# Moving the k' copy and z to ScalarE, the normalised output ahead of the residual tail, and spreading the gathers in an adaLN transformer block

**Trace summary.** How to read it: one execution, slowest core, us unless ns; L and a number is a source line. 1 busy time by engine, 2 the same in 40 slices (tenths; PEclk the granted TensorE clock), 3 DMA queues, 4 the chain that set the end, 5 groups by cost and what they waited for, 6 DMA issues and landing times.

```text
span 1827.7 us, 40716 instructions
## 1 busy us (share of the span) xinstructions
PE 1583.6 (87%) x15384; PEld 1147.1 (63%) x15384; DVE 1293.8 (71%) x3451; ACT 573.5 (31%) x1058; POOL 769.2 (42%) x991
## 2 busy tenths in 40 slices
PE   3399998899899999999998998999989998899345
PEld 1176775676566766676676766677656775677233
DVE  6578887775887578866878678876777778765421
ACT  2322342333414323233423323233423333242121
POOL 3445445524453443544454343633354243632210
PEclk8699998988979898899989899799988999889556
DMA  6001011100110010100111001100111001100000
GB/s 189 26 7 36 19 42 17 41 12 20 39 34 18 18 46 10 33 25 19 42 16 36 18 17 36 36 25 13 43 17 41 13 22 36 34 13 8 23 15 3
DMA packets 66014, 52.89 MB, mean 29 GB/s; under 512 B 32400, under 2 KB 59680, under 8 KB 65824
## 3 DMA queue, kind: packets, MB, share of 16 engines
q1 hardware_dynamic: 40608, 43.77, 7.9%
q0 software_dynamic: 25216, 6.49, 2.2%
HBM read 32.13 MB, written 17.87 MB: 27 GB/s over the span
## 4 chain that ended last, share of the span: by engine, by line
PE 44%; DVE 21%; issue 17%; POOL 9%; ACT 6%; DMA 2%; SPq 1%; DVEq 0%; POOLq 0%; ACTq 0%
PE ps L895 7%; PE ps L739 4%; PE ps L741 3%; PE ps L742 3%; PE ps L789 3%; PE ps L797 3%; POOL rs L551 3%; PE ps L810 2%; PE ps L887 2%; PE ps L1021 2%; DVE big L1619 2%; DVE stage L1560 2%; DVE qk_max L1423 2%; PE ps L782 1%; PE ps L998 1%
## 5 line engine op out<-in xcount | busy, mean ns | idle before, releaser
L551 POOL TENSOR_TENSOR rs<-ve,nhalf 128x1 f32<-128x1 f32 x256 | 155.1, 612 | 670.7 <-DVE ve L1385 670.1
L895 PE MATMUL ps<-v_aug,stage 128*128 128x33 f32 x2048 | 262.1, 288 | 0.0
L895 PEld LDWEIGHTS ps<-v_aug,stage 128*128 128x128 f32 x2048 | 261.4, 209 | 0.0
L739 PE MATMUL ps<-Whl,zT 128*128 128x512 f16 x512 | 212.4, 415 | 10.0 <-ACT zT L1141 10.0
L741 PE MATMUL ps<-Whl,zT 128*128 128x512 f16 x512 | 208.3, 407 | 0.0
L742 PE MATMUL ps<-Whl,zT 128*128 128x512 f16 x512 | 205.0, 400 | 0.0
L1153 ACT ACTIVATE qk_e<-qk_e,w_max 128x512 f32<-128x512 f32 x128 | 92.2, 721 | 348.6 <-DVE qk_e L1431 314.6
L797 PE MATMUL ps<-qkt 32*128 32x128 f32 x2048 | 154.6, 287 | 4.9 <-DVE stage L1545 4.9
L797 PEld LDWEIGHTS ps<-qkt 32*128 32x128 f32 x2048 | 129.6, 190 | 27.3 <-issue 14.4
L1423 DVE TENSOR_REDUCE qk_max<-ps 128x16 f32<-128x512 f32 x128 | 88.0, 687 | 68.9 <-PE ps L749 67.1
L789 PE MATMUL ps<-Wo_s,ogT 128*128 128x256 f32 x512 | 133.3, 406 | 0.7 <-ACT ogT L1164 0.7
(11 more groups left out here) (313 smaller groups left out, 3391.5 us busy)
## 6 DMA issues: line engine op xcount, KB each, us to landing
xt<-in_L_attn_x_dram SPq DMA_DIRECT2D x64, 128.0 KB, 2.3
out_dram<-ob SPq DMA_DIRECT2D x64, 128.0 KB, 1.7
x_rows<-x SPq DMA_DIRECT2D x64, 128.0 KB, 3.3
mod_b<-mod_rows SPq DMA_DIRECT2D x8, 640.0 KB, 4.1
mod_f<-mod_rows SPq DMA_DIRECT2D x8, 384.0 KB, 4.5
Wf<-in_L_ffn_w_dram SPq DMA_DIRECT2D x2, 1024.0 KB, 10.3
mod_a<-mod_rows SPq DMA_DIRECT2D x8, 256.0 KB, 3.7
big<-in_L_wmod_dram SPq DMA_DIRECT2D x1, 1536.0 KB
```

Source lines behind the costliest of these rows:

```text
L551: pool.tensor_tensor(dst, src, nhalf[0:dst.shape[0], :], ALU.pow).then_inc(done, 1)
L739: pe.matmul(ps[:, bank, :], zT[:, i % 2, 0, c, :], Whl[:, 0, c, nn], start=(first and c == 0), stop=False)
L895: mm = pe.matmul(ps_sums[:, g // 2, 4 * (g % 2) + r, :], probs[:, r, g, :], v_aug[:, 4 * r + g, :], start=False, stop=True, skip_group_che ...
```

**Starting point.**

| | before |
|---|---|
| median of 3 runs (lowest to highest) | 1835.19 us (1832.59 to 1845.11) |
| the profiled execution: time, span | 1829.47 us, 1827.7 us |
| granted TensorE clock, mean over the execution | 0.873 |
| busy over the span: TensorE, VectorE, ScalarE, GpSimd | 1583.6, 1293.8, 573.5, 769.2 us |
| one batch's stretch, 903 to 1107 us: TensorE, VectorE, ScalarE, GpSimd busy | 187.53, 150.98, 63.95, 92.89 us |
| granted clock in that stretch | 0.91 |
| chain from 880 to 960 us, largest lines | issue 26.1%, GpSimd's power 7.7%, VectorE's rank counts 5.1% and probabilities 4.3%, three gathers 3.2% each |
| chain from 955 to 1110 us, largest lines | issue 9.1%, TensorE L895 8.9%, L739 6.0%, L789 5.6%, L741 5.2%, L742 5.2% |
| idle TensorE until VectorE's o_n, in total | 55.6 us (29.7 at the weight load, 25.9 at the matmul) |

**Computes.**

```
mod = (silu(c) @ wmod)                      # sa, ca, ga, sb, cb, gb per batch
h = layernorm(x) * (1 + ca) + sa
# attention: z = (h - mean) / sqrt(var + eps), then
v, p = split(ln(h) @ W_in); q = softmax(ln(h) @ Wq + bq); k = softmax(ln(h) @ Wk + bk)
k = (1 - smear) * k + smear * k_prev        # k'
attn = tril(einsum(q, k) * mask); o = einsum(attn / (attn.sum(-1) + eps), v)
x = x + ga * ln(silu(p) * o @ W_out)        # x1
h = layernorm(x) * (1 + cb) + sb            # h2
# expert block: the 127 tokens of h with the largest router weights are gathered,
# go through attention, rope and an MLP, and are written over out; the other rows are
# h * (1 - selected)
x = x + gb * expert(h)
```

**Patch.**

- ScalarE copies k' out of PSUM, right behind its copy of q; before, VectorE did at the start of a slot.
- ScalarE computes z as rs * h - mean * rs, with bias and scale from GpSimd, which makes them in three small operations (z_scale); before, VectorE computed z and GpSimd made only the power.
- On VectorE, h2 and the router product (tail_h, tail_i) come behind o_n.
- GpSimd: the residual products of out come behind the gated output; the expert parts of hooks 4*i+1 and 4*i+2 come ahead of xb and of those products; the gathers of positions and mask rows leave the place of the gather of x1 (hook 10) for hook 12.
- In the expert part, ScalarE counts two columns of the ranks at hook 5 and one at hook 6, in place of one and two. The wait for the scatter goes from GpSimd to VectorE, ahead of the new indices.

```diff
@@ -482,8 +484,10 @@
...
+            pool.dma_start(pos_i[0:K, :], pos_rows[0:K, :]).then_inc(s["scattered"], 16)
             clink(pool.memset(ones_f[:], 1.0))
             clink(pool.memset(nhalf[:], -0.5))
+            clink(pool.memset(minus[:], -1.0))
             clink(pool.memset(ones_bf[:], 1.0))
@@ -550,6 +554,14 @@
...
+            def z_scale(t):
+
+                pool.wait_ge(var2, t + 1)
+                after(pool, z_ready, t)
+                step(pool.tensor_tensor(z_shift[:], mv[:, 1, 0:1], minus[:], ALU.mult))
+                link(pool.tensor_tensor(rs[:, 1:2], ve[:, 1:2], nhalf[:], ALU.pow))
+                pool.tensor_tensor(z_shift[:], z_shift[:], rs[:, 1:2], ALU.mult).then_inc(rstd2, 1)
+
             def z_low(t):
@@ -575,30 +587,21 @@
...
                 hook(4 * i)
+
+                hook(4 * i + 1)
                 if tail:
...
                     pool.tensor_tensor(xb[:], xt[:, (i - 1) % NT, :], mod_b[:, 1, :], ALU.add).then_inc(xb_ready, 1)
-
-                hook(4 * i + 1)
                 if tail:
...
                 if ahead:
-                    power(rs[:, 1:2], ve[:, 1:2], var2, t + 4, rstd2)
+                    z_scale(t + 3)
                     z_low(t + 3)
-                if tail:
-
-                    pool.wait_ge(h2_ready, t)
-                    if i >= 3 or not first:
-
-                        pool.wait_ge(out_stored[(i - 3) % 4], fourth(b, i - 3) if i >= 3 else fourth(b - 1, i - 3 + NT))
-                    link(pool.tensor_tensor(ob[:, (i - 1) % 2, :], h2[:], mod_b[:, 4, :], ALU.mult))
-                    pool.tensor_tensor(ob[:, (i - 1) % 2, :], ob[:, (i - 1) % 2, :], x1[:, (i - 1) % 4, :],
-                                       ALU.add).then_inc(ob_ready, 1)
@@ -622,11 +625,14 @@
...
                 hook(4 * i + 2)
-                if i == NT - 1 and not first:
-
-
-                    pool.wait_ge(pool_const, 1)
-                    pool.wait_ge(s["scattered"], b * 16)
+                if tail:
+                    pool.wait_ge(h2_ready, t)
+                    if i >= 3 or not first:
+
+                        pool.wait_ge(out_stored[(i - 3) % 4], fourth(b, i - 3) if i >= 3 else fourth(b - 1, i - 3 + NT))
+                    link(pool.tensor_tensor(ob[:, (i - 1) % 2, :], h2[:], mod_b[:, 4, :], ALU.mult))
+                    pool.tensor_tensor(ob[:, (i - 1) % 2, :], ob[:, (i - 1) % 2, :], x1[:, (i - 1) % 4, :],
+                                       ALU.add).then_inc(ob_ready, 1)
@@ -634,9 +640,13 @@
...
                 pool.wait_ge(s["idx_ready"], b + 1)
+                pool.indirect_dma_start(x1s[0:K, :], None, x1_rows,
+                                        bass.IndirectOffsetOnAxis(ap=idx_x[0:K, :], axis=0)
+                                        ).then_inc(s["x1s_loaded"], 16)
+
+            def gathers_mask(b):
+
                 off = bass.IndirectOffsetOnAxis
-                pool.indirect_dma_start(x1s[0:K, :], None, x1_rows, off(ap=idx_x[0:K, :], axis=0)
-                                        ).then_inc(s["x1s_loaded"], 16)
                 pool.indirect_dma_start(pos_i[0:K, :], None, pos_rows, off(ap=idx_m[0:K, :], axis=0)
@@ -654,6 +664,8 @@
...
                     gathers(b)
+                if part == "index2":
+                    gathers_mask(b)
                 if part == "gathered":
@@ -674,7 +686,7 @@
...
                 power(rs[:, 0:1], ve[:, 0:1], var1, t + 1, rstd1)
-                power(rs[:, 1:2], ve[:, 1:2], var2, t + 1, rstd2)
+                z_scale(t)
                 after(pool, zT_psum, t)
@@ -1142,6 +1154,10 @@
...
             def z_high(t):
+                act.wait_ge(rstd2, t + 1)
+                after(act, zl_ready, t)
+                act.activation(z[:], hbuf[:], ACT.Identity, bias=z_shift[:, 0:1], scale=rs[:, 1:2]
+                               ).then_inc(z_ready, 1)
                 act.wait_ge(z_ready, t + 1)
@@ -1172,6 +1188,9 @@
...
                 act.activation(qT, ps[:, 2, :].rearrange("p (g t) -> p g t", g=G), ACT.Copy).then_inc(qT_ready, 1)
+                act.wait_ge(kT_psum, t + 1)
+                after(act, kb_psum, t)
+                act.activation(ksT, ps[:, 3, :].rearrange("p (g t) -> p g t", g=G), ACT.Copy).then_inc(ks_ready, 1)
                 if i > 0:
@@ -1212,7 +1231,7 @@
...
                     act.wait_ge(s["wbc_ready"], b + 1)
-                    for c in ((0,), (1, 2))[n]:
+                    for c in ((0, 1), (2,))[n]:
                         flink(act.activation(w_junk, w_bc, ACT.Sign, bias=nwf[:, c:c + 1],
@@ -1396,6 +1415,7 @@
...
                 dve.wait_ge(rstd1, b * NT + i + 1)
+                after(dve, z_ready, b * NT + i)
                 step(dve.scalar_tensor_tensor(hbuf[:], xt[:, i, :], mv[:, 0, 0:1], mod_a[:, 0, :], ALU.subtract,
@@ -1407,16 +1427,9 @@
...
-            def ln_2d():
+            def ln_2d(t):
+                after(dve, rstd2, t)
                 aggregate(1, 3, var2)
-
-            def ln_3(b, i):
-                t = b * NT + i
-                dve.wait_ge(rstd2, t + 1)
-                after(dve, zl_ready, t)
-                dve.tensor_scalar(z[:], hbuf[:], mv[:, 1, 0:1], rs[:, 1:2], ALU.subtract, ALU.mult
-                                  ).then_inc(z_ready, 1)
-
@@ -1519,10 +1532,6 @@
...
-                dve.wait_ge(kT_psum, t + 1)
-                after(dve, scores_b, t)
-                after(dve, kb_psum, t)
-                dve.tensor_copy(ksT, ps[:, 3, :].rearrange("p (g t) -> p g t", g=G)).then_inc(ks_ready, 1)
                 if i > 0:
@@ -1575,23 +1584,16 @@
...
                     sync()
-                    ln_2d()
+                    ln_2d(b3 * NT + i3)
                 if tail:
...
                     tail_g(i1)
-                if ahead:
-                    ln_3(b3, i3)
-                if tail:
-                    sync()
-                    tail_h(b1, i1)
...
                 step(dve.tensor_tensor(den[:], q_sum[:, i % 2, :], eps_row[:], ALU.mult))
-                if tail:
-                    tail_i(b1, i1)
                 if more:
@@ -1604,12 +1606,16 @@
...
                 hook(4 * i + 2)
+                if tail:
+                    tail_h(b1, i1)
+                    tail_i(b1, i1)
...
+                    sync()
                     fl(dve.tensor_scalar(wf[:], w_all[:], rb_col[:, 0:1], None, ALU.add))
@@ -1656,6 +1662,7 @@
...
                     dve.wait_ge(s["idx_psum"], b + 1)
+                    dve.wait_ge(s["scattered"], (b + 1) * 16)
                     dve.tensor_copy(idx_x[kk, :], ps[kk, 6, 0:1])
@@ -1836,7 +1842,7 @@
...
 PART_AT = {3: ["wf"], 4: ["wbc"], 5: ["rank0"], 6: ["rank1"], 7: ["least"], 8: ["thr"], 9: ["place"], 10: ["index"],
-           13: ["gathered"], 14: ["norm"], 15: ["hn"], 16: ["hnT"], 17: ["qkv"], 18: ["rope"], 19: ["mask"],
+           12: ["index2"], 13: ["gathered"], 14: ["norm"], 15: ["hn"], 16: ["hnT"], 17: ["qkv"], 18: ["rope"], 19: ["mask"],
            20: ["mask_sel", "scores0"], 21: ["scores1"], 22: ["probs0"], 23: ["probs1"], 24: ["values"],
...
 PARTS = [part for place in sorted(PART_AT) for part in PART_AT[place]]
```

More of the change, by code:

```diff
@@ L193, in adaln_kernel @@
         rs = sb("rs", [P, 8])
+        z_shift = sb("z_shift", [P, 1])
+        minus = sb("minus", [P, 1])
         hbuf = sb("hbuf", [P, D])
@@ L350, in adaln_kernel @@
         setup_links = sem("setup_links")
-        DVE_LINKS, POOL_LINKS, ACT_LINKS = 144, 21, 1
+        DVE_LINKS, POOL_LINKS, ACT_LINKS = 144, 37, 1
         FDVE_LINKS, FPOOL_LINKS = 53, 0
@@ L476, in _ @@
                 sp.wait_ge(out_stored[i % 4], fourth(B - 1, i))
-            sp.wait_ge(s["scattered"], 16 * B)
+            sp.wait_ge(s["scattered"], 16 * (B + 1))
         @block.gpsimd
@@ L1796, in _ @@
                 sync()
-                ln_2d()
-                ln_3(0, i)
+                ln_2d(i)
             for n in (1, 0):
```

**After the run.** The edit saved 1.1% of the run time.

The changed kernel took 1814.56 us (1813.26 to 1819.08) against 1834.51 us before: ratio 0.9894, 95% interval 0.9853 to 0.9935. It is 20 us faster where 75 us was forecast, and outside the range of 1715 to 1808 us.

The account below looks back on a forecast made before the run. It took VectorE, GpSimd and issue time to pace the first half of a batch's slots, TensorE the second. 52 + 25 + 10 - 12 = 75 us, so 1835 - 75 = 1760 us, range 1715 to 1808 us.

Parts of the forecast that it names:

- The forecast of 25 us for this term: Two of three gathers (5.1 us) move behind v_dec, where GpSimd is idle; 3.5 us counted in each of 7 batches.
- four such slots in each of seven batches: Slots where TensorE stands still until VectorE's o_n, to come 1.85 us earlier: 28 x 1.85 = 52 us gained.
- At a clock that falls less: Earlier starts of TensorE's projections, at a clock that falls less, and the other slots: about 10 us gained.
- The 12 us taken off for ScalarE: Sign-and-square pair ahead of q exponential and u's eviction in one slot, z ahead of q and k' copies: 12 us lost.
- The way to a slower time: z's three GpSimd operations, each about 0.6 us, and one more on ScalarE, in all 64 slots: about 1876 us, held unlikely.

**Why the prediction missed its size.**

**What the 20 us are.** The gain comes from moving two of the three gathers (of positions and mask rows) away from a place where they held up GpSimd's decayed values (v_dec), on which TensorE waited. Done alone on the kernel before, that move gave a ratio of 0.9921 (0.9891 to 0.9951), about 14.5 us. With this move alone taken out of the changed kernel, it took 1841.31 us, 0.67% (0.36 to 0.99%) above the kernel before, where the whole change lies 1.06% below it. The other parts of the change have no gain that the runs show: without the gathers' move they cost 12 us, and with it the whole change (0.9894) can't be told from the move alone (0.9921), as the intervals overlap; even between their far ends the other parts are worth 18 us. The forecast of 25 us for this term lies between the 14.5 us of the move by itself and the 27 us by which its absence slowed the changed kernel. Part of it was handed on: TensorE's wait for v_dec, 13.6 us, vanished, while that for the normalised rows of the expert block (hn), which VectorE makes, rose from 22.4 to 36.0 us; with the gathers put back it was 18.9 us. With the move alone TensorE's idle time in the loop was 91.5 us against 92.0, so the gain lies in its busy time, of which the clock explains a part.

**The step that failed: "four such slots in each of seven batches", 52 us.** The forecast took a 3.80 us wait of TensorE for VectorE's normalised output (o_n) from one slot, and applied VectorE's 1.85 us of relief to four slots of a batch, because the chain of waits showed VectorE there. The relief itself came: in slot 1 o_n ended 2.15 us earlier, counted from the start of VectorE's gate operation of that slot, as z, its wait and h2 left, and also the router product (0.38 us), which the forecast left out. But TensorE's own waits show one such slot in a batch, not four: in the whole kernel before it waited for that output 10 times, 25.9 us in all, and seven of these waits, 2.26 to 3.81 us each, stood in slot 1. Elsewhere VectorE's saving didn't reach TensorE: all its waits for VectorE together went from 97 to 103 us, although that for o_n fell by 23. VectorE's own idle time grew from 533.9 to 553.7 us (its wait for the query and key projections from 67.1 to 157.4 us). A share of the chain isn't a wait that can be taken away, as the next engine may be right behind.

**And in that one slot most of the gain was handed back.** The output came earlier, and the wait for it went from 25.9 to 3.2 us over the kernel. But h2 and the router product, about 1 us, now stand between it and the threshold that TensorE needs next. Two tiny operations there went from 0.17 us to 1.20 and 0.64 us, each ending 0.03 us behind an operation of GpSimd: the first behind the gated product, the second behind the residual product that the change put there. TensorE's wait for the threshold rose from 9.6 to 27.7 us. Take the stretch from VectorE's gate operation in slot 1 to that in slot 2. Its account on VectorE, from rows: 1.1 us of work (z and the k' copy) and 0.96 us of idle time go, the two operations cost 1.5 us more and h2 with the router product 0.3 us, and the sum ahead of the two takes 0.2 us less. That leaves 0.5 us, and 0.49 us was measured. The stretch was 26.98 to 27.00 us in the six batches before, whether TensorE waited 2.26 or 3.81 us in it, and 26.49 to 26.50 us after: TensorE's wait wasn't what set its length. Putting h2 behind the threshold gave nothing (ratio 0.9902 against 0.9894), and the wait reappeared at the next operation. With three rank counts cut from 1024 to 128 columns, 3.3 us less of VectorE's work in the same stretch and wrong tokens chosen, it went from 26.50 to 23.71 us and the kernel to 1775.71 us, ratio 0.9693. So VectorE's list is the pace here, which is shown. That the slowdown beside GpSimd cost 1.5 us is read from rows. One part of it has a run: where the residual product came later, the operation of 0.64 us took 0.17 us again.

**"At a clock that falls less", about 10 us: didn't come.** In the loop the granted clock was 0.90 before and after: one wait fell away ahead of the projections and another came behind them. The clock does matter: with the rank counts cut it rose to 0.92, and with a third of the projections left out of the changed kernel it fell to 0.87, so that 83 us of matmuls less shortened the loop by 8.8 us. The Trainium skill, TensorE: Matmul & The Clock Gate, Part 1, says that the throttled state is the default and activity releases it; the traces agree, with 0.87 for the loop in which TensorE had less to do and stood idle for 125 us instead of 84.

**The 12 us taken off for ScalarE: not seen.** In the changed kernel TensorE's wait in the output sums for ScalarE's eviction of u (the new part of the state) is 1.1 us in all. For an exponential of ScalarE it waits once, 11.7 us in the first batch, as it did before. No run takes ScalarE's new operations out, so their price isn't measured by itself. TensorE's waits for ScalarE together went from 59 to 53 us.

**The way to a slower time** was put down to three GpSimd operations of 0.6 us for z. They took 0.18, 0.54 and 0.19 us. But a slower kernel did lie near: with the gathers left in place the same change loses 0.67%. There GpSimd's two residual products, 0.73 us each, came between the gathers and v_dec, and TensorE's wait for v_dec was 27.3 us instead of 13.6. That these 13.7 us are the loss of 12 us is read from the trace; no run has the products' move alone.

**What to carry over.**

Before a saving on one engine is counted, list the waits of the engine that paces: how often it waits for that engine's result and how long in all; this total, here 25.9 us, bounds the idle time of that wait that can go. A share of the chain doesn't. The clock comes on top, if no other wait follows: with the rank counts cut, the loop lost 6 us of TensorE's idle time and 23.5 us of its busy time. Then look for the next thing that it needs from the same engine: in a stretch where one list is the pace, what helped was taking work off the list (3.3 us of rank counts), while moving h2 behind a result moved the wait to the following one. An operation with a long hold on its engine, such as a gather on GpSimd, is best put where the engine's next result isn't due, and other work behind it adds to the hold, as the two residual products did.

**What the runs showed of the hardware.**

- An operation of VectorE on 128x8 numbers took 1.20 us instead of 0.17 us in seven batches, each time ending 0.03 us behind GpSimd's 128x512 product, and the next one took 0.64 us, ending 0.03 us behind GpSimd's 128x256 product. With the second product out of the way it took 0.17 us. The router product took up to 1.39 us instead of 0.42. The Trainium skill, GPSIMD Engine Reference, section 1 Specifications, has GpSimd's SBUF interfaces shared with VectorE, with contention when VectorE's instruction is in a two-port mode or has two SBUF inputs. The rows agree with that; no run here took the two conditions apart.
- With less work TensorE's clock fell: 83 us of matmuls fewer in the loop of the changed kernel went with 41 us more idle time and a mean granted clock of 0.87 instead of 0.90.
- An indirect gather of 127 rows held GpSimd for 2.55 to 2.66 us on the mean of eight, both for positions of four bytes and for mask rows.
